# Lead steps of a fused graph kernel: which engine centres the weights, casts the edge rows and scales the rows, and where the cosine stands

### Which function is being tuned?

```python
# x: 50000 x 256, 12500 edges, edge_attr 12500 x 64, 100 node types
q, k, v = split(x @ W_qkv.T + b_qkv)                  # 8 heads of 32
att  = einsum(q[dst], k[src]) / sqrt(32)
p    = segment_softmax(att, dst)
x1   = layernorm(x + segment_sum(p * v[src], dst) @ W_ff.T + b_ff)
cut  = 0.5 * (cos(edge_weight * pi / 5) + 1) * (edge_weight < 5)
w    = (edge_attr @ W_dist + b_dist) * cut
agg  = segment_sum(table[node_type][src] * w, dst)
out  = layernorm(x1 + concat([x1, agg]) @ W_comb + b_comb)
```

### Which lines change?

The centring of `bc` and of the lower half of `wc` goes from DVE to ACT (the means are negated, so that they are added as a bias), and so does the cast of the edge rows. The chain that makes the cosine's argument is split: the gather indices are made in lead step 2, the folding of the angle goes to step 9, the Sin to step 10 and the cutoff factor to step 12. In step 9, the first with an edge block, ACT's and DVE's parts of that block stand ahead of their dense work. In steps that carry a block, ACT scales all four row groups (before, three, and DVE the fourth). Three smaller things: `x_transposes(0)` comes ahead of the column mean on PE, the order of the first loads changes, and the query bias, which the split rows don't need, is no longer copied there.

```diff
-        return 3 if not relaxed(g + 1) else 2 if ...
+        return 4 if not relaxed(g + 1) else 2 if ...
 # SP: b_ff's two loads ahead of w_comb's, b_comb's behind x's first step
 # PE
+        pe.wait_ge(s_id, 1)
+        x_transposes(0)
         pe.wait_ge(s_const, 1)
         pe.wait_ge(s_wchain, 2)
...
-        pe.wait_ge(s_id, 1)
-        x_transposes(0)
 # ACT
-            act.activation(b_rows[0:1], b_raw[0:1], ACT.Copy).then_inc(s_brow, 1)
+            act.activation(b_rows[0:1, 1:3], b_raw[0:1, 1:3], ACT.Copy).then_inc(s_brow, 1)
...
         zT_copy(0)
+        act.wait_ge(s_wsum, 5)
+        act.activation(bc[:], bc[:], ACT.Identity, bias=bc_mean[:]).then_inc(s_wchain, 1)
+        for c in range(DC, 2 * DC):
+            act.activation(wc[:, c, :], wc[:, c, :], ACT.Identity, bias=wc_mean[:, c:c + 1]).then_inc(s_wchain, 1)
         std1(0)
         for g in range(G):
             b = g - LEAD
+            if b == 0:
+                parts(0)
             if inside(g + 1):
                 std1(g + 1)
-            if within(b):
+            if within(b) and b:
                 parts(b)
...
-            if g == 3:
-                act.wait_ge(s_echain, 7)
-                act.activation(ct[:, 3, :], ct[:, 2, :], ACT.Sin, ...).then_inc(s_sin, 1)
...
+            if g == 1:
+                act.wait_ge(s_rows, 16 * 4)
+                act.activation(rows_f[:, 0:3, :], rows_i[:], ACT.Copy).then_inc(s_ef, 1)
...
+            if g == LEAD + 1:
+                act.wait_ge(s_echain, 9)
+                act.wait_ge(s_idx, 1)
+                act.activation(ct[:, 3, :], ct[:, 2, :], ACT.Sin, ...).then_inc(s_sin, 1)
             if within(b):
                 v_copy(b)
 # DVE
-        dve.tensor_scalar(bc[:], bc[:], bc_mean[:], None, ALU.subtract).then_inc(s_wchain, 1)
...
-        def edge_floats(): ...
         def edge_cutoffs():
...
+            dve.tensor_tensor(ct[:, 3, :], at_columns[:, 1, :], cols[:, 2, :], ALU.is_equal).then_inc(s_ec, 1)   # at_columns: PSUM
...
-            dve.tensor_tensor(ct[:, 1, :], cols[:, 1, :], cols[:, 2, :], ALU.is_equal).then_inc(s_echain, 1)
...
-        def final(g): ...
...
         moments(0)
-        for c in range(DC, 2 * DC):
-            dve.tensor_scalar(wc[:, c, :], wc[:, c, :], wc_mean[:, c:c + 1], None, ALU.subtract).then_inc(s_wchain, 1)
         stats(1)
         moments(1)
+        dve.wait_ge(s_wchain, 3)
         rstd1(0)
...
+            if b == 0:
+                receiver_low(0)
+                source_low(0)
             if inside(g + 2):
                 stats(g + 2)
-            if within(b):
+            if within(b) and b:
                 receiver_low(b)
...
-                final(g - 1)
-            if g == 1:
-                edge_floats()
+                dve.sem_inc(n_od, 1)
             if g == 2:
                 edge_cutoffs()
-            if g == 4:
-                edge_indices()
+            if g == LEAD:
+                edge_angles()
+            if g == LEAD + 3:
+                edge_cuts()
```

More of the change, by code:

```diff
@@ L169, in build @@
     yn = sb("yn", [P, SLOTS, ROWS * D])
-    row_sum = sb("row_sum", [P, SLOTS, ROWS])
     junk = sb("junk", [P, ROWS, D])
@@ L439, in split @@
     def split(g):
-        return 3 if not relaxed(g + 1) else 2 if g < AFTER + T - B - B // 2 else 1 if g < AFTER + 35 else 0
+        return 4 if not relaxed(g + 1) else 2 if g < AFTER + T - B - B // 2 else 1 if g < AFTER + 35 else 0
     def within(b):
@@ L471, in _ @@
                 sp.dma_start(pairs_i[:, k, :], a.rearrange("(r n) -> r n", n=PAIRS)).then_inc(o_rows, 16)
+            sp.dma_start(bff_col[:], b_ff.rearrange("(c p) -> p c", p=P)).then_inc(s_w1, 16)
+            sp.dma_start(bff_row[:], b_ff.rearrange("(a n) -> a n", a=1).to_broadcast([P, D])).then_inc(s_w1, 16)
             sp.dma_start(wc[:], w_comb.rearrange("(c p) n -> p c n", p=P)).then_inc(s_wc, 16)
             sp.dma_start(xin[:, 0, :], x_steps[0]).then_inc(n_x[0], 16)
-            sp.dma_start(bff_row[:], b_ff.rearrange("(a n) -> a n", a=1).to_broadcast([P, D])).then_inc(s_w1, 16)
-            sp.dma_start(bc[:], b_comb.rearrange("(a n) -> a n", a=1).to_broadcast([P, D])).then_inc(s_w1, 16)
-            sp.dma_start(bff_col[:], b_ff.rearrange("(c p) -> p c", p=P)).then_inc(s_w1, 16)
+            sp.dma_start(bc[:], b_comb.rearrange("(a n) -> a n", a=1).to_broadcast([P, D])).then_inc(s_wc, 16)
             for to, a in ((src_o, src), (dst_o, dst), (weight_o, weight)):
@@ L735, in _ @@
         pool.sem_inc(o_done, 1)
-        pool.wait_ge(s_w1, 16 * 3)
+        pool.wait_ge(s_w1, 16 * 2)
         for g in range(2):
@@ L1203, in bias_copies @@
             act.wait_ge(s_blow, 1)
-            act.activation(b_rows[0:1], b_raw[0:1], ACT.Copy).then_inc(s_brow, 1)
-            act.activation(b_hi[HD:HD + 1], b_raw[HD:HD + 1], ACT.Copy).then_inc(s_blow, 1)
+            act.activation(b_rows[0:1, 1:3], b_raw[0:1, 1:3], ACT.Copy).then_inc(s_brow, 1)
+            act.activation(b_hi[HD:HD + 1, 1:3], b_raw[HD:HD + 1, 1:3], ACT.Copy).then_inc(s_blow, 1)
         def parts(n):
@@ L1290, in _ @@
         act.activation(first_root[:], one_col[:], ACT.Sqrt, bias=eps_col[:])
-        act.wait_ge(s_w1, 16 * 3)
+        act.wait_ge(s_w1, 16 * 2)
         zT_copy(0)
+        act.wait_ge(s_wsum, 5)
+        act.activation(bc[:], bc[:], ACT.Identity, bias=bc_mean[:]).then_inc(s_wchain, 1)
+        for c in range(DC, 2 * DC):
+            act.activation(wc[:, c, :], wc[:, c, :], ACT.Identity, bias=wc_mean[:, c:c + 1]).then_inc(s_wchain, 1)
         std1(0)
@@ L1303, in _ @@
                 zT_copy(g + 1)
-            if g == 3:
-                act.wait_ge(s_echain, 7)
-                act.activation(ct[:, 3, :], ct[:, 2, :], ACT.Sin, bias=half_pi[:], scale=-float(np.pi) / CUTOFF).then_inc(s_sin, 1)
             if inside(g - 1):
@@ L1321, in _ @@
                     act.activation(mix_hi[:, k, :], w_mix[:, k, :], ACT.Copy).then_inc(s_mix, 1)
+            if g == LEAD + 1:
+                act.wait_ge(s_echain, 9)
+                act.wait_ge(s_idx, 1)
+                act.activation(ct[:, 3, :], ct[:, 2, :], ACT.Sin, bias=half_pi[:], scale=-float(np.pi) / CUTOFF).then_inc(s_sin, 1)
             if within(b):
@@ L1339, in _ @@
                 act.wait_ge(c_same, 16 * NCH)
+                act.wait_ge(s_echain, 11)
                 scaled(0)
@@ L1439, in _ @@
             dve.tensor_copy(rank_i[:], rank[:]).then_inc(q_rank, 1)
-        dve.wait_ge(s_wc, 16)
+        dve.wait_ge(s_wc, 16 * 2)
         dve.wait_ge(s_id, 1)
@@ L1446, in _ @@
         dve.tensor_reduce(wc_mean[:, 0:DC], wc[:, 0:DC, :], AX.X, ALU.add).then_inc(s_wsum, 1)
-        dve.wait_ge(s_w1, 16 * 3)
         dve.tensor_reduce(bc_mean[:], bc[:], AX.X, ALU.add).then_inc(s_wsum, 1)
@@ L1450, in _ @@
         dve.wait_ge(s_wsum, 3)
-        dve.tensor_scalar(bc_mean[:], bc_mean[:], 1.0 / D, None, ALU.mult).then_inc(s_wsum, 1)
-        dve.tensor_scalar(wc_mean[:, DC:2 * DC], wc_mean[:, DC:2 * DC], 1.0 / D, None, ALU.mult).then_inc(s_wsum, 1)
-        dve.wait_ge(s_wsum, 5)
-        dve.tensor_scalar(bc[:], bc[:], bc_mean[:], None, ALU.subtract).then_inc(s_wchain, 1)
+        dve.tensor_scalar(bc_mean[:], bc_mean[:], -1.0 / D, None, ALU.mult).then_inc(s_wsum, 1)
+        dve.tensor_scalar(wc_mean[:, DC:2 * DC], wc_mean[:, DC:2 * DC], -1.0 / D, None, ALU.mult).then_inc(s_wsum, 1)
         dve.wait_ge(s_cm, 1)
@@ L1466, in pairs @@
             return a.rearrange("p (b t) -> p b t", t=2)
-        def edge_floats():
-            dve.wait_ge(s_rows, 16 * 4)
-            dve.tensor_copy(rows_f[:, 0:3, :], rows_i[:]).then_inc(s_ef, 1)
         def edge_cutoffs():
             dve.wait_ge(s_ep, 1)
-            dve.tensor_copy(cols[:].rearrange("p k t -> p (k t)"), ps[:, 7, 0:4 * T]).then_inc(s_ec, 1)
-            dve.wait_ge(s_ec, 1)
[L1477 to L1482, removed]
+            at_columns = ps[:, 7, 0:4 * T].rearrange("p (k t) -> p k t", t=T)
@@ new lines, in edge_cutoffs @@
+            dve.tensor_copy(cols[:], at_columns).then_inc(s_echain, 1)
+            dve.tensor_scalar(ct[:, 2, :], at_columns[:, 3, :], -1.0, None, ALU.mult).then_inc(s_echain, 1)
+            dve.wait_ge(s_echain, 2)
+            dve.tensor_tensor(ct[:, 0, :], at_columns[:, 3, :], ct[:, 2, :], ALU.max).then_inc(s_echain, 1)
+            dve.tensor_tensor(ct[:, 3, :], at_columns[:, 1, :], cols[:, 2, :], ALU.is_equal).then_inc(s_ec, 1)
+            dve.wait_ge(s_echain, 3)
+            dve.tensor_scalar(ct_i[:], ct[:, 0, :], 0.5 / CUTOFF, None, ALU.mult).then_inc(s_echain, 1)
@@ new lines, in edge_cutoffs @@
+            dve.wait_ge(s_echain, 4)
+            dve.tensor_copy(ct[:, 1, :], ct_i[:]).then_inc(s_echain, 1)
+            dve.wait_ge(s_ec, 1)
+            dve.scalar_tensor_tensor(out=idx[:, :, 4:6], in0=pairs(ct[:, 3, :]), scalar=SKIP, in1=pairs(cols[:, 1, :]), op0=ALU.mult, op1=ALU.add).then_inc(s_ec, 1)
+            dve.tensor_scalar(src_i[:], cols[:, 0, :], 0.0, None, ALU.max).then_inc(s_ec, 1)
```

(25 more changed lines are left out.)

### Where does the old version spend its time?

The page is one execution under the profiler, slowest core; times in us unless marked ns, Lnnn a source line. Parts: engine busy times, 40 slices in busy tenths (PEclk is TensorE's granted clock), DMA queues, the critical chain, the costliest instruction groups (busy, mean ns, idle before and its releaser), DMA issues.

```text
span 1062.4 us, 26176 instructions
## 1 busy us (share of the span) xinstructions
PE 1014.2 (95%) x7400; PEld 962.1 (91%) x7400; DVE 929.6 (88%) x2648; ACT 839.9 (79%) x2548; POOL 864.4 (81%) x774
## 2 busy tenths in 40 slices
PE   4989999999999999999999899989999999999993
PEld 3879999999999999999988788879999999999993
DVE  6988888888999998989889999769999999999992
ACT  1977777777777777777798999887898888888883
POOL 4688888888888888888699999776888888888884
PEclk9999999999999999999999999999999999999997
DMA  5667778666666666666566667957666666666641
GB/s 166 220 223 245 263 253 284 238 231 223 230 230 237 220 230 228 223 228 231 187 232 220 210 235 258 301 178 195 183 192 195 192 202 196 200 195 201 204 138 43
DMA packets 121385, 227.30 MB, mean 214 GB/s; under 512 B 33697, under 2 KB 61464, under 8 KB 121162
## 3 DMA queue, kind: packets, MB, share of 16 engines
q1 hardware_dynamic: 103994, 189.54, 54.4%
q0 software_dynamic: 17248, 36.08, 10.9%
HBM read 137.84 MB, written 93.59 MB: 218 GB/s over the span
## 4 chain that ended last, share of the span: by engine, by line
PE 88%; DVE 5%; ACT 3%; issue 2%; POOL 1%; DMA 1%; DVEq 0%; ACTq 0%; SPq 0%; POOLq 0%
PE ps L898 11%; PE ps L1026 8%; PE ps L877 7%; PE ps L937 5%; PE ps L938 4%; PE ps L939 4%; PE ps L892 4%; PE ps L893 4%; PE ps L891 4%; PE ps L1065 4%; PE ps L1038 2%; PE ps L1007 2%; PE ps L1037 2%; PE ps L1036 2%; PE ps L1006 2%; PE ps L959 2%
## 5 line engine op out<-in xcount | busy, mean ns | idle before, releaser
L710 POOL TENSOR_TENSOR zin<-xin,bff_row 128x1024 f32<-128x1024 f32 x98 | 233.2, 2381 | 32.2 <-DVE stat L1513 16.0
L1541 DVE SCALAR_TENSOR_TENSOR yn<-ps,r,bc 128x256 f32<-128x256 f32 x391 | 169.0, 473 | 52.1 <-PE ps L893 35.2
L898 PE MATMUL ps<-w_mix,zT 128*128 128x256 f32 x780 | 181.9, 383 | 10.7 <-ACT zT L1153 8.1
L898 PEld LDWEIGHTS ps<-w_mix,zT 128*128 128x128 f32 x780 | 143.9, 191 | 32.0 <-ACT zT L1153 10.9
L1168 ACT ACTIVATE junk<-yn 128x256 f32<-128x256 f32 x391 | 157.7, 416 | 2.2 <-DVE yn L1541 2.2
L1513 DVE BATCH_NORM_STATS2 stat<-zin 128x6 f32<-128x256 f32 x391 | 135.4, 407 | 0.0
L763 POOL DMA_INDIRECT xs<-in_x_dram,idx x98 | 94.2, 961 | 29.6 <-issue 29.6
L751 POOL DMA_INDIRECT ty<-in_node_type_dram,src_i x98 | 96.8, 988 | 26.0 <-issue 25.7
L787 POOL DMA_INDIRECT out_dram<-oe,idx x98 | 98.0, 1000 | 24.1 <-issue 20.3
L891 PE MATMUL ps<-mix_hi,z_hi 128*128 128x256 f32 x392 | 113.9, 291 | 0.0
L757 POOL DMA_INDIRECT xd<-in_x_dram,idx x98 | 94.4, 964 | 23.0 <-issue 22.5
(11 more groups left out here) (227 smaller groups left out, 3561.4 us busy)
## 6 DMA issues: line engine op xcount, KB each, us to landing
xin<-in_x_dram SPq DMA_DIRECT2D x97, 512.0 KB, 3.8
out_dram<-on SPq DMA_DIRECT2D x97, 512.0 KB, 3.3
xd_o<-xdT SPq DMA_DIRECT2D x49, 256.0 KB
v_o<-vT SPq DMA_DIRECT2D x49, 256.0 KB, 2.2
v<-v_o SPq DMA_DIRECT2D x49, 256.0 KB, 2.7
xd<-xd_o SPq DMA_DIRECT2D x49, 256.0 KB, 3.7
abc<-a_o SPq DMA_DIRECT2D x196, 64.0 KB, 2.7
sbc<-same_o SPq DMA_DIRECT2D x49, 128.0 KB, 3.1
```

The lines of the kernel that those rows point to most:

```text
L710: pool.tensor_tensor(z, xx, bb, ALU.add).then_inc(n_z, 1)
L898: last = mm(ps[0:np_, half(g, j), (j % 2) * D:(j % 2 + 1) * D], zT[:, g % 2, k, j * P:j * P + np_], w_mix[:, k, :], start=k == 0, stop=k = ...
L1541: last = dve.scalar_tensor_tensor(out=yn[0:np_, q, j * D:(j + 1) * D], in0=ps[0:np_, half(g, j), (j % 2) * D:(j % 2 + 1) * D], scalar=r1[0 ...
```

### What were the times without the change?

| what | before |
|---|---|
| median of 3 runs | 1068.73 us (1066.28 to 1071.12) |
| profiled execution | 1064.08 us, its span 1062.4 us, mean granted PE clock 0.989 |
| busy, share of the span | PE 95%, DVE 88%, POOL 81%, ACT 79% |
| 20 to 30 us | PE 8.72, DVE 9.97, ACT 4.93 of 10 us |
| 40 to 60 us | PE 17.12, DVE 19.14, ACT 19.79, POOL 16.12 of 20 us |
| 60 to 80 us | PE 17.10, DVE 14.67, ACT 14.42, POOL 17.60 of 20 us, granted clock 0.91 |
| 180 to 580 us | PE 397.98, DVE 361.92, ACT 302.69, POOL 332.46 of 400 us |

### What happened to the run time?

New time over old: 1.0044, so close to no change.

| | before | after |
|---|---|---|
| median of 20 runs | 1065.01 us (1063.11 to 1071.12) | 1070.58 us (1068.29 to 1072.84) |
| ratio to before | | 1.0044, 95% interval 1.0033 to 1.0054 |
| profiled span, mean granted PE clock | 1062.4 us, 0.989 | 1069.8 us, 0.988 |

The change made the kernel slower by 0.44% by that ratio; the medians are 5.6 us apart. The first three runs of before had a median of 1068.73 us; with 17 more it is 1065.01 us. Executions of the kernel before fall into two groups, 1063 to 1067 us and 1068 to 1072 us (3 of these 20 lie in the upper one, 5 to 8 of the 17 to 26 timed beside each experiment), while all 20 of the kernel after lie above 1068 us.

What follows compares the result with a forecast made beforehand. From about 80 us PE was taken to set the pace, with DVE and then ACT full ahead of it. Terms 4.9 + 0.3 + 2.9 + 1.4 - 1.8 = 7.7 us, plus 0.8 us, gave 1060.2 us, range 1055 to 1066.

Steps and rivals of the forecast that it cites:

- Whatever makes PE reach that stretch earlier should come off the end nearly whole: From about 80 us PE sets the pace (397.98 of 400 us busy, 180 to 580 us), hiding DVE and ACT work.
- 4.9 us from moving the two centrings off DVE: Early lead: DVE loses centring of bc (2.40 us, ahead of w_mix) and wc (2.58 us, ahead of second statistics); ACT idle.
- 2.9 us from the Sin and its table loads: Between 36 and 67 us, where ACT is full, two 1.28 us table loads and the Sin between them leave it.
- 1.4 us from the order of the first block's parts: First block step: ACT's parts no longer stand behind a 1.35 us wait for statistics; 1.4 us gained.
- 1.8 us given back in step 10: Loads and Sin (2.9 us) ahead of the copy of v, plus 0.50 us scaling, against 1.6 us waits; 1.8 us reach PE once.
- 0.3 us for the cast: Lead: the 1.69 us cast leaves DVE, but PE and ACT need over 4 us a lead step; 0.3 us counted.
- 0.8 us for the other operations that leave DVE: Added to the 7.7 us sum for the other operations leaving DVE: 0.8 us.
- The strongest way to slower, ACT's fourth row group pacing 49 blocks: Extra 0.50 us scaling delays the copy of v in 49 block steps: +24.5 us, 1084 us; chance of slower overall 0.05.

### Why was the prediction wrong?

The forecast was 1060.2 us, a gain of 8.5 us over 1068.73 us, the median of the first three executions; the change lost 5.6 us against 1065.01 us, the median of twenty.

- **The main cause.** In the first dense step that carries an edge block, DVE waits for POOL's scaling of two steps earlier, a wait that after the change only keeps a count in order, and the change put the folding of the cosine's angle right behind it. Block 0, the first edge block, came 4.0 us earlier than before, but POOL's scaling only 1.5 us. So DVE, now early, stood about 3.2 us (before: 2.2 us) and then ran the folding into POOL's next bias addition, where its first operation took 2.27 us in place of 0.25 us. PE waited 6.24 us for DVE's part of the next block (before: 0.96 us) and then ran at the lower clock, 1.2 of 2.4 GHz, for 5.7 us; that block took 18.12 us in place of 10.32 us. With DVE's wait taken away, the count given by POOL and nothing else changed, the kernel took 1059.08 us, 11.5 us less than with it and 0.7% less than the kernel before. With the folding alone moved back to the lead it still took 1069.36 us.
- **"Whatever makes PE reach that stretch earlier should come off the end nearly whole"** (the stretch from about 80 us on, where PE is full). This is the step that failed. Block 0 did end 4.0 us earlier, but the next block lost 7.8 us: it waits for DVE, and DVE waited for POOL, which was busy 17.6 of 20 us from 60 to 80 us before and after alike. The waits of the kernel before already showed it (DVE waits 2.2 us for POOL's scaling); the prediction went by the waits of PE and ACT and does not mention POOL. Without DVE's wait the rule holds for what the lead really gained: the kernel came out 6.4 us ahead of the kernel before timed beside it, and 9.3 us ahead with the first loads in their old order as well. That 1059.08 us lies so near the forecast of 1060.2 us is in part chance, because the centring term below was wrong there too (dense step 2 came 1.4 us later than before) and the forecast counted down from 1068.73 us.
- **4.9 us from moving the two centrings off DVE.** The two rows add up to 4.98 us. Wrong by 7 us: dense step 2 came 2.2 us later. The 2.40 us and 2.58 us were for the most part no work of DVE but time held by POOL's bias addition (of the two wc operations one took 0.34 us and the other 2.31 us, while POOL added from 19.09 to 21.44 us). With them gone, the addition of the identity, 0.49 us before, stood in POOL's way and took 4.72 us; with POOL's addition held back it took 0.49 us again, but a scaling of two elements then took 1.78 us.
- **The new order of the first loads, which had no term.** It made DVE wait for the load of bc ahead of the identity, which so began 0.5 us later than before, just behind the start of POOL's addition (11.45 against 11.32 us). With the old order put back, and DVE's wait for POOL taken away, dense step 2 came 1.7 us earlier than before and the kernel took 1055.79 us, against 1059.08 us with the new order.
- **2.9 us from the Sin and its table loads.** Right where it was counted: between dense steps 2 and 5 the lead gained 3.0 us. What it is worth at the end stays open: with the Sin and the folding back in the lead the kernel took 0.5 us more, within the spread, where the traces leave 2.0 us.
- **1.4 us from the order of the first block's parts.** Right, with 1.3 us between the lead's end and the first q product; 1.5 us more came, unforeseen, because PE no longer fell to the lower clock there, which it did in the kernel before after a wait of 2.42 us.
- **1.8 us given back in step 10, where the loads and the Sin stand ahead of the copy of v.** It did not show: ACT still waited for PE ahead of that copy, 3.58 us in the change and 0.47 us with DVE's wait taken away. With the folding in the lead as well, the copy follows the Sin at once and that block takes 9.67 us against 9.2 us of later ones, so at most 0.5 us comes back.
- **0.3 us for the cast and 0.8 us for the other operations that leave DVE.** No run tells them apart from the rest.
- **The strongest way to slower, ACT's fourth row group pacing 49 blocks.** Its sum, 1060.2 + 24.5, is 1084.7 and not 1084 us. It did not happen either. Done alone in the kernel before it gave 1062.86 us, not told from 1065.08 us. The time did end on the slower side, by a way that had no price in the prediction.
- **What was not seen at all.** Because PE stalled, POOL caught up with DVE, and its bias addition then covered DVE's cutoff factor (2.35 us) and three steps that make the softmax masks (2.2 to 2.7 us, where they took 0.6 to 1.1 us). That cost 1.3 us at block 4 and 3.0 us more by block 31.

### What carries over to other kernels?

Before forecasting that an earlier start reaches the end, walk the list of every engine across the border of the stage and look for waits on the engine that does not get earlier; here such a wait was worth at most 3 us while both engines were late, and 11.5 us, with what followed from it, once one of them was early. Where a DVE operation shows ten times its usual length (4.72 us against 0.49 us), look what POOL runs at that time: here the time belonged to the meeting, not to the operation, and moving the operation away handed the meeting to the next one. A count that only keeps a semaphore in step can be given by the engine whose order it follows, so that nobody waits for it.

### What did the runs show of the hardware?

- DVE operations that met POOL's bias addition (2.4 us, two SBUF inputs) were held until it ended, down to two elements a partition: a scaling of 128x2 elements took 1.78 us, the folding's first operation on 128x98 took 2.27 us, a cast of 112x898 took 2.56 us, against 0.23, 0.25 and 0.62 us when they ran clear of it. A scaling of 128x1 elements was not held: 0.15 us in the middle of an addition (at 13.13 us in the kernel before), the same as clear of one. The hold works the other way too: beside a mask step of 1.08 us that began first (at 356.52 us in the kernel before) POOL's next gather issue took 1.65 us in place of 0.95 us. The short operations of the folding and POOL's gathers did not hold each other (0.21 to 0.26 us and 0.95 us each). The Trainium skill, "SBUF — State Buffer", section "Who interferes with whom", says that DVE and GpSimd share one port pair as an exclusive lock, taken by tensor_scalar, copies and casts in a two-port mode and by DVE operations with two SBUF inputs against a GpSimd operation that reads SBUF; the rows of held operations agree with it.
- The scaling on DVE that also writes a sum took 0.47 to 0.48 us, also where it lay inside POOL's addition (at least 32 blocks of the change with the fourth row group back on DVE), and the mask steps of that form 1.14 us in every run. DVE operations with one input in PSUM kept their length (0.26 us at 36.06 us in the kernel after, inside POOL's addition, where a scaling from SBUF just behind was held to 0.46 us). The same section of the Trainium skill exempts tensor_scalar with an accumulator output, and one-SBUF-input operations outside the two-port modes; the rows agree.
- PE's clock fell to its lower level, 1.2 of 2.4 GHz (matmuls 0.21 us apart in place of 0.12 us; granted clock 0.70 from 80 to 90 us in the kernel after), after waits of 2.42, 3.8 and 6.24 us at the start of the block steps, and did not fall there after 1.1 and 0.9 us. In the kernel after the slow matmuls were about 26 of 0.095 us more each, 2.5 us on top of the 6.24 us.
